# Bias rows of four head-pair units: one partition group per unit instead of one per head of a pair

## The diff under test

The 32-partition groups of `db_` and `Bhl` now belong to one unit u = s % 4 = 2 hf + g each, and the 512 columns hold all 8 heads of that unit. So `bias` issues one product of 512 columns per gradient tile instead of two of 256; `bias_rows` reads both its products from the same partition group instead of from two; the two splits work on 36 partitions x 512 columns instead of 100 x 256; the initial load copies 2 KB rows. On ScalarE `bias_high` now stands ahead of `deviation` in an odd step.

```diff
--- before.py
+++ after.py
@@ -302,11 +302,9 @@
                 src = A["L0_attn_W1"].rearrange("(a h) c d -> h c a d", h=2)[hh]
                 sp.dma_start(W1s[hh * 64:hh * 64 + 64, :, :], src).then_inc(w0_loaded, 16)
             sp.wait_ge(zeros_ready, 1)
-            for g in range(2):
-                for h in range(2):
-                    src = A["L0_attn_b1"].rearrange("(a h) o d -> h o a d", h=2)[h]
-                    n = 32 * (2 * g + h)
-                    sp.dma_start(b0[n:n + 4, :].rearrange("p (a d) -> p a d", a=NP), src.broadcast_to([4, NP, HD])).then_inc(rows_loaded, 16)
+            for u in range(4):
+                src = A["L0_attn_b1"].rearrange("h a d -> a (h d)")[:, 512 * (u // 2):512 * (u // 2) + 512]
+                sp.dma_start(b0[32 * u:32 * u + 4, :], src.broadcast_to([4, 512])).then_inc(rows_loaded, 16)
             for r in (0, 32):
                 sp.dma_start(gb2[r:r + 1, 0, :], A["L0_attn_gamma"].rearrange("h a d -> a (h d)")).then_inc(rows_loaded, 16)
                 sp.dma_start(gb2[r:r + 1, 1, :], A["L0_attn_beta"].rearrange("h a d -> a (h d)")).then_inc(rows_loaded, 16)
@@ -513,9 +511,9 @@
 
             def bias_high(m):
                 if 0 <= m < 2 * NC:
-                    w = slice(256 * (m % 2), 256 * (m % 2) + 256)
+                    r = slice(64 * (m % 2), 64 * (m % 2) + 36)
                     act.wait_ge(CHUNK["bias_ready"], m + 1)
-                    act.activation(Bhl[0:100, w], db_[0:100, w], ACT.Copy).then_inc(CHUNK["bias_high"], 1)
+                    act.activation(Bhl[r, :], db_[r, :], ACT.Copy).then_inc(CHUNK["bias_high"], 1)
 
             def squares_q(s):
                 if s in AFTER:
@@ -555,9 +553,9 @@
                 else:
                     take_xk(s), take_turned(s - 2), squares(s), squares_q(s)
                 take_u(s)
-                deviation(s)
                 if s % 2:
                     bias_high((s - 3) // 2)
+                deviation(s)
                 if s == RANKS:
                     act.wait_ge(ranks_turned, 1)
                     act.activation(rpT[:, :, :, :], misc[:, :].rearrange("p (k t r) -> p k t r", k=2, t=NT), ACT.Copy).then_inc(ranks_taken, 1)
@@ -839,9 +837,9 @@
 
             def bias_low(m):
                 if 0 <= m < 2 * NC:
-                    w = slice(256 * (m % 2), 256 * (m % 2) + 256)
+                    r = slice(64 * (m % 2), 64 * (m % 2) + 36)
                     dve.wait_ge(CHUNK["bias_high"], m + 1)
-                    dve.scalar_tensor_tensor(out=Bhl[0:100, w], in0=Bhl[0:100, w], scalar=C("low_minus")[0:100, :], in1=db_[0:100, w], op0=ALU.mult, op1=ALU.add).then_inc(CHUNK["bias_split"], 1)
+                    dve.scalar_tensor_tensor(out=Bhl[r, :], in0=Bhl[r, :], scalar=C("low_minus")[r, :], in1=db_[r, :], op0=ALU.mult, op1=ALU.add).then_inc(CHUNK["bias_split"], 1)
 
             def update(s):
                 if s in LIVE:
@@ -1279,11 +1277,10 @@
                         pe.wait_ge(CHUNK["xhat_ready"], min(s, 4 * NC))
                     if s > 4:
                         pe.wait_ge(CHUNK["normed_ready"], s - 4)
-                    hf, g = s % 4 // 2, s % 2
+                    r = slice(32 * (s % 4), 32 * (s % 4) + 4)
+                    rows = Bhl[r, :].rearrange("p (a h c) -> p h a c", a=4, h=2)
                     for h in range(2):
-                        r = slice(32 * (2 * g + h), 32 * (2 * g + h) + 4)
-                        rows = Bhl[r, 256 * hf:256 * hf + 256].rearrange("p (a c) -> p a c", a=4)
-                        pe.matmul(quad[:, 2 + h, :].rearrange("p (q a c) -> p q a c", q=2, a=4), pair[r, :], rows.unsqueeze(1).broadcast_to([4, 2, 4, HD]),
+                        pe.matmul(quad[:, 2 + h, :].rearrange("p (q a c) -> p q a c", q=2, a=4), pair[r, :], rows[:, h].unsqueeze(1).broadcast_to([4, 2, 4, HD]),
                                   start=True, stop=False, skip_group_check=True)
 
             def product(s, T, q):
@@ -1356,11 +1353,8 @@
             def bias(m):
                 if 0 <= m < 2 * NC:
                     pe.wait_ge(CHUNK["grad_ready"], 2 * m + 2)
-                    for g in range(2):
-                        for h in range(2):
-                            n = 32 * (2 * g + h)
-                            last = pe.matmul(db_[n:n + 32, 256 * (m % 2):256 * (m % 2) + 256], C("pair_t"), by_pair(gw[:, 2 * m % 4 + g, :])[:, :, h, :],
-                                             start=False, stop=True, skip_group_check=True)
+                    for u in (2 * m % 4, 2 * m % 4 + 1):
+                        last = pe.matmul(db_[32 * u:32 * u + 32, :], C("pair_t"), gw[:, u, :], start=False, stop=True, skip_group_check=True)
                     last.then_inc(CHUNK["bias_ready"], 1)
 
             def dW(s):
```

## What the kernel has to compute

```
B, L, DM, H, HD, K = (4, 512, 128, 16, 64, 64)
def step(carry, inp):
    W, bb = carry
    ...
    Z1 = xk_c @ W + bb
    mu = Z1.mean(-1, keepdims=True)
    std = jnp.sqrt(Z1.var(-1, keepdims=True) + EPS)
    x_hat = (Z1 - mu) / std
    ...
    grad_x = (HD * gxh - gxh.sum(-1, keepdims=True) - x_hat * (gxh * x_hat).sum(-1, keepdims=True)) / (HD * std)
    dW = jnp.einsum('bhkc,bhkd->bhcd', eta * xk_c, grad_x)
    db = (eta * grad_x).sum(-2, keepdims=True)
    Wn, bn = (W - dW, bb - db)
    Zq = xq_c @ Wn + bn
    ...
```

## Baseline

| | |
|---|---|
| time, median of 3 | 926.38 us |
| the profiled execution's own time | 926.01 us |
| its span | 924.2 us |
| TensorE (PE) busy | 861.4 us, 93% |
| VectorE (DVE) busy | 776.4 us, 84% |
| ScalarE (ACT) busy | 553.7 us, 60% |
| GpSimd (POOL) busy | 638.0 us, 69% |
| TensorE busy, 60 to 118 us | 53.58 of 58 us |
| TensorE busy, 205 to 234 us | 28.68 of 29 us |

### Profiler output for the unedited kernel

The page is one execution under the profiler, slowest core; times in us unless marked ns, Lnnn a source line. Parts: engine busy times, 40 slices in busy tenths (PEclk is TensorE's granted clock), DMA queues, the critical chain, the costliest instruction groups (busy, mean ns, idle before and its releaser), DMA issues.

```text
span 924.2 us, 19886 instructions
## 1 busy us (share of the span) xinstructions
PE 861.4 (93%) x7832; PEld 602.6 (65%) x7832; DVE 776.4 (84%) x1180; ACT 553.7 (60%) x845; POOL 638.0 (69%) x582
## 2 busy tenths in 40 slices
PE   2778999999997899999999999999999999999997
PEld 2566878788776797565576575565565665665564
DVE  7889999999997647978878979878979878879876
ACT  4546566766653555576576566576566666566663
POOL 5387788888883144786785876775876875776873
PEclk9799999999997999999999999999999999999999
DMA  8100000000000601010121120120120110120110
GB/s 216 50 2 2 2 2 3 2 2 4 3 2 1 182 2 41 40 67 22 46 67 33 49 79 21 46 66 24 59 78 22 46 67 23 60 78 21 46 53 24
DMA packets 25077, 38.29 MB, mean 41 GB/s; under 512 B 9444, under 2 KB 15608, under 8 KB 22936
## 3 DMA queue, kind: packets, MB, share of 16 engines
q1 hardware_dynamic: 23352, 34.74, 12.1%
q10 hardware_dynamic: 1632, 2.27, 0.8%
HBM read 28.29 MB, written 1.43 MB: 32 GB/s over the span
## 4 chain that ended last, share of the span: by engine, by line
PE 54%; DVE 24%; issue 12%; POOL 7%; ACT 3%; DMA 1%; SPq 0%; POOLq 0%; DVEq 0%
PE bank L1240 11%; PE bank L1242 10%; PE bank L1241 10%; DVE hdh L1034 6%; PE bank L1550 3%; PE quad L1582 3%; DVE add L1043 3%; PE bank L1406 2%; DVE mx L1027 2%; POOL arena L1151 2%; PE quad L1295 2%; POOL arena L1157 2%; PE bank L1601 1%; PE bank L1395 1%; PE quad L1378 1%
## 5 line engine op out<-in xcount | busy, mean ns | idle before, releaser
L1027 DVE TENSOR_REDUCE mx<-quad 128x4 f32<-128x2048 f32 x64 | 146.4, 2287 | 37.5 <-PE quad L1582 37.4
L1208 POOL CAST hdh<-xn 128x512 fp32r<-128x512 f32 x96 | 66.1, 689 | 155.1 <-ACT xn L662 155.1
L679 ACT ACTIVATE ex<-quad 128x2048 f32<-128x2048 f32 x64 | 120.6, 1884 | 59.0 <-PE quad L1592 59.0
L1210 POOL TENSOR_TENSOR hdl<-hd,hdh 128x512 fp32r<-128x512 f32 x96 | 129.6, 1350 | 7.7
L1210 POOL TENSOR_TENSOR hdl<-xn,hdh 128x512 fp32r<-128x512 f32 x96 | 128.9, 1343 | 7.7
L1240 PE MATMUL bank<-hdh,W2h 128*128 128x512 f32 x256 | 113.8, 445 | 6.1 <-DVE hdl L1037 5.4
L662 ACT ACTIVATE xn<-bank,b1c 128x512 f32<-128x512 f32 x128 | 87.8, 686 | 26.8 <-POOL hdl L1210 19.2
L662 ACT ACTIVATE hd<-bank,b1c 128x512 f32<-128x512 f32 x112 | 76.9, 687 | 44.7 <-PE bank L1242 29.1
L1241 PE MATMUL bank<-hdh,W2l 128*128 128x512 f32 x256 | 101.1, 395 | 0.0
L1242 PE MATMUL bank<-hdl,W2h 128*128 128x512 f32 x256 | 101.1, 395 | 0.0
L1240 PE MATMUL bank<-cH,W1h 128*128 128x512 f32 x192 | 81.0, 422 | 0.7 <-DVE cL L1054 0.7
(11 more groups left out here) (315 smaller groups left out, 2167.4 us busy)
## 6 DMA issues: line engine op xcount, KB each, us to landing
cwB<-gate_rows SPq DMA_DIRECT2D x16, 1024.0 KB, 4.7
kx<-kqh SPq DMA_DIRECT2D x32, 64.0 KB, 2.1
qx<-kqh SPq DMA_DIRECT2D x32, 64.0 KB, 2.1
W1r<-in_L_ffn_W SPq DMA_DIRECT2D x1, 1024.0 KB, 10.0
kx<-kql SPq DMA_DIRECT2D x16, 64.0 KB, 2.1
qx<-kql SPq DMA_DIRECT2D x16, 64.0 KB, 2.1
rec<-rec_rows SPq DMA_DIRECT2D x32, 32.0 KB, 2.2
out<-fin SPq DMA_DIRECT2D x4, 256.0 KB, 2.3
```

What stands on the lines that cost most here:

```text
L679: act.activation(ex[:, t % 2, :, :], quad[:, :, :], ACT.Exp, scale=float(AD) ** -0.5).then_inc(ROUND["exps_ready"], 1)
L1027: dve.tensor_reduce(mx[:, t, :, 0], quad[:, :, :], AX_X, ALU.max, negate=True).then_inc(ROUND["score_max"], 1)
L1208: pool.tensor_copy(hdh[:, m % RING, :], tile(n)).then_inc(ROUND["pool_split"], 1)
L1210: pool.tensor_tensor(hdl[:, m % RING, :], tile(n), hdh[:, m % RING, :], ALU.subtract).then_inc(ROUND["pool_split"], 1)
```

## On the chip

The kernel now needs 1.4% more time.

The changed kernel takes 937.56 us (median of 4 runs, 935.36 to 940.82) against 926.79 us in the same series: ratio 1.0136, 95% interval 1.0111 to 1.016, so it is slower. The profiled execution took 940.72 us, with a span of 938.9 us, 3.2 us more than this median; its trace is read for where the time goes, and the medians for how much. With it and eight more, thirteen executions of the changed kernel are on record, 935.36 to 941.09 us with a median of 940.48 us, so the median of four lies on the low side.

What follows compares the result with a forecast made beforehand. TensorE was taken to bound the first layer's loop most of the time; 1.5 us a period over about 5.75 periods gives 8.6 us, plus 0 to 2 us before 123 us: 935 us, range 930 to 939.5 us.

Steps and rivals of the forecast that it cites:

- TensorE is the limit of the loop: First layer's loop: TensorE busy 28.68 of 29 us from 205 to 234 us; the other 7 us of a period run elsewhere.
- +0.43 us for each bias call: Calls of `bias`: four products side by side become two, each with 512 columns, +0.43 us per call, two calls a period.
- +0.2 us for each row pair: `bias_rows`: from the same group the second product must follow the first, +0.2 us per call, three calls a period.
- 1.5 us a period: Four-step period of the first layer's loop: 2 x 0.43 + 3 x 0.2 = 1.5 us longer.
- 0 to 2 us before 123 us: Before 123 us: TensorE has slack; `bias_high` delays `deviation` some 0.5 us in odd steps, mostly hidden; 0 to 2 us in all.
- the 1.3 us between `deviation` and GpSimd's start: Odd steps before 123 us: GpSimd takes the tile only 1.3 us later, when free, hiding most of the delay.
- 5.75 periods: Loop from 123 to 290 us: about 5.75 four-step periods, giving 8.6 us.
- The strongest way to the other side: TensorE's pairs already ran in sequence; fewer bias instructions save about 0.1 us in each of 16 calls: about 925 us; faster 0.05.

## Looking back

### Why the prediction held, and where its terms were off

**The main cause is lost overlap of small products on TensorE.** With the two row products (which spread the bias over the tokens) made to read one partition group, and nothing else, the kernel before took 931.6 instead of 927.18 us (+0.50%). With the four bias products (which add the gradient's column sums to the running bias) made to write two groups of PSUM partitions instead of four, it took 933.11 us (+0.62%). With both kinds spread over the groups again the changed kernel took 928.78 us (+0.22%). The three shares add to 1.34%; the whole change measured 1.36% (interval 1.11 to 1.6%; by medians 937.56 against 926.79 us, 10.8 us). So close a match is in part chance: the median of all thirteen executions on record of the changed kernel, 940.48 us, is 1.4% above the 927.18 us of the kernel before in the series of these runs.

**TensorE is the limit of the loop: right.** The forecast put two bias calls and three row pairs of a four-step period on the chain. The chain after shows just these, and the period grew from 29.14 to 30.65 us.

**+0.43 us for each bias call: slightly too large.** It was taken as two waves of 256 columns becoming two of 512. The call went from 0.63 to 0.98 us where TensorE was already at work and to 1.05 us where it had waited: +0.35 to +0.42 us.

**+0.2 us for each row pair: slightly too small.** The pair went from 0.43 to 0.66 us, and to 0.70 us after a wait. Alone this lengthened the four periods from step 15 to step 31 (the loop has 32, counted from 0) by 2.51 us, 0.63 us each, as 3 x 0.2 had it.

The Trainium skill, page "TensorE: Matmul & The Clock Gate", Part 3 on packing small matmuls, states that products in different row groups start within a few ns of one another, and its table "Why this matters for your kernels" the same of outputs in different groups of 32 PSUM partitions. The traces agree: two row products last 0.50 us together from two groups and 0.73 us from one, and a bias call takes 0.63 us on the chain into four groups of PSUM partitions and 0.99 us, with the same products, into two.

**1.5 us a period: right**, though two small errors cancelled in it: 2 x 0.43 was too much for the bias calls (alone they cost 3.11 us in those four periods, 0.78 us each), and nothing stood there for the wider split on VectorE (0.69 instead of 0.43 us), with which 0.42 us, 0.1 us each, stayed when the overlap was put back. Together 0.63 + 0.78 + 0.1 = 1.5 us.

**0 to 2 us before 123 us: mis-sized.** Between its first step and its twelfth (at 125 us before, 129 us after) the changed kernel loses 2.7 us (from 1.18 to 3.87 us behind the kernel before, by the start of the operation that writes x_hat). The forecast saw only ScalarE's new order there, and the order is not the reason for the sum: with it undone the loss is 2.9 us (from 1.27 to 4.17 us). Where the order did cost, at step 3, it was not by the 0.5 us of a longer copy: the copy now waits for the bias call, and `deviation` (ScalarE's square root, which x_hat needs) behind it too, so that VectorE waited 1.70 us for `deviation`. The call took 1.92 us there, at a granted clock of 0.50, against 1.05 us at full clock with the old order. Nor were the 1.3 us between `deviation` and GpSimd's start free time, as the forecast had it. Most of them were work in between, as two lines from the timeline of the kernel before show:

```profile
212.36 0.18 DVE L800 RECIPROCAL sm<-sm 128x8 f32<-128x8 f32 x1
...
212.58 0.69 DVE L806 TENSOR_TENSOR arena<-quad,sm 128x512 f32<-128x512 f32 x1
```

From the end of the second, 213.27 us, to GpSimd's start at 213.47 us only 0.20 us are left; after the change GpSimd waits 0.15 us there.

The bias calls are on the chain in this part too; alone, with two groups, they cost 0.5 us there, and with all overlap put back 0.75 us are lost. No single part accounts for the rest, and a share of it belongs to the execution: the granted clock is 0.50 for some microseconds in this part, at other times in each trace. With only the row products' groups changed the kernel even gained, from 0.09 us behind the kernel before to 0.97 us ahead of it. How much the change alone costs there stays open.

**The end of the loop was not in the sum.** From the loop's last x_hat to its end (the next entry on VectorE that both chains share, 305.43 us before and 319.84 us after) the lag grows by another 2.8 us, from 11.64 to 14.41 us. For part of this stretch the granted clock is 0.50, that is 1.2 GHz, after TensorE had been busy for only 0.32 of the 2 us from 298 to 300. Stretches of the kernel after (start:end, length, busy us with counts of TensorE, its weight loads, VectorE, ScalarE, GpSimd, granted clock, DMA share, GB/s):

```profile
302.00:307.00 5.00, 3.15 (x39) 2.01 (x39) 1.82 (x4) 1.38 (x3) 0.00 (x0) 0.50 0.00 0
307.00:312.00 5.00, 5.00 (x44) 3.80 (x45) 3.31 (x7) 1.38 (x4) 0.00 (x0) 0.50 0.00 0
```

and its chain there:

```profile
296.25 0.75 DVE Bhl L842
...
299.78 0.74 PE bank L1417
300.52 0.43 PE bank L1418
300.95 0.43 PE bank L1417
301.37 0.43 PE bank L1418
301.80 1.15 PE quad L1283 x2
...
306.90 1.19 PE quad L1283 x2
```

The same place in the chain of the kernel before:

```profile
287.30 0.47 PE bank L1423
287.77 0.23 PE bank L1424
288.00 0.23 PE bank L1423
288.23 0.24 PE bank L1424
288.47 0.43 PE quad L1286 x2
...
292.81 0.80 PE quad L1286 x2
```

The two row pairs cost 1.15 and 1.19 us, where they had cost 0.43 and 0.80 us: +1.1 us. Not all of this is lost overlap. The second pair ran at a granted clock of 0.50 in both kernels, and its +0.39 us is. The first ran at full clock before and at 0.50 after, and the four products ahead of it, which the change does not touch, took 2.02 us instead of 1.17 us for the same reason: +0.85 us, since the clock had fallen earlier against the work. The wider split is on the chain itself with 0.75 us (0.35 us before): +0.4 us. Another 1.1 us arises before the split, where the changed kernel's granted clock is 0.54 and 0.61 in the stretches 286 to 288 and 288 to 290 us and that of the kernel before stays at 1.00 to 288 us; 0.7 us are won back behind it. With only the row products' groups changed this last part of the lag was 0.40 us, with only the bias products' 0.0 us, and with all overlap put back 1.5 us (its four products took 2.02 us too). So a good part of the 2.8 us is the clock in this one execution, and how much of that the change brings about is not shown.

**Not of the change.** About 1.2 us of the profiled execution's lag arises before the loop. The kernel that differs only in `bias`, which first runs at about 60 us, shows 0.95 us of it too, so that much belongs to the execution.

**The total.** The forecast was 935 us with a range of 930 to 939.5 us; the median of the four timed executions is 937.56 us. That it lies inside owes something to luck: the median of all thirteen on record, 940.48 us, lies above the range. The price of a period came out as forecast. The sum took 5.75 periods; between the twelfth and the last x_hat there are five, in which the lag grew by 7.8 us. In the profiled execution, 14.4 us behind the kernel before at the loop's end, the rest comes from before the loop (1.2 us), its start (2.7 us, forecast at 0 to 2) and its end (2.8 us, not in the forecast).

**The strongest way to the other side did not come about.** It had the pairs run one after the other already before the change, with a time of about 925 us. They ran together: two products of about 0.5 us lasted 0.50 us.

### What to carry to other kernels

In this kernel, products that use only 4 rows or 32 columns of TensorE's array were cheap only while their neighbours used other partition groups. Before merging or moving such products, see in the trace whether several of them last as long as one. If they do, count columns per group, not in all: here 64 instructions fewer in the trace meant 10.8 us more, since the columns were spread over half the groups. A layout that is simpler for the other engines (here 36 x 512 instead of 100 x 256) can also be slower on them, when their time goes by columns and not by partitions. And when two traces are compared, look at the granted clock of each stretch first: here a bias call took 1.92 us in one execution and 1.05 us in another, with the same code of TensorE.

### What the runs showed of the hardware that was not expected

- ScalarE's copy of 36 x 512 took 0.59 us against 0.36 us for 100 x 256, and 0.60 us for 128 x 512; VectorE's split took 0.69 to 0.75, 0.43 and 0.74 us for the same shapes. A third of the partitions with twice the columns is as dear as the full tile.
- In the prologue twelve products of 256 columns stood 0.12 us apart in some executions (the kernel before, and the one with row products from one group) and 0.21 us in others (the changed kernel, its two variants, and the kernel before with two groups for the bias), with the granted clock at 1.00 in all of them. Timeline of the kernel before and of the kernel with two groups for the bias:

```profile
20.45 0.28 PE L1241 MATMUL bank<-xth,wkl 128*128 128x256 f32 x1
20.57 0.29 PE L1242 MATMUL bank<-xtl,wkh 128*128 128x256 f32 x1
```

```profile
20.54 0.41 PE L1241 MATMUL bank<-xth,wkl 128*128 128x256 f32 x1
20.76 0.41 PE L1242 MATMUL bank<-xtl,wkh 128*128 128x256 f32 x1
```

  Their code is the same up to there. Products of the same shape also stand 0.21 us apart where the granted clock is 0.50 (from 62.7 us in the changed kernel). What sets the spacing stays open; it shifts an execution by about 1 us.
- The changed kernel's four timed executions lie between 935.36 and 940.82 us (941.09 us with all thirteen), those of the kernel before between 926.01 and 927.27 us in the same series. The mean granted clock goes with it in part: 0.983 in the two executions under 936 us and 0.980 in those above 940 us, but 0.976 in one of 938.23 us. Why the spread grew stays open.
